# A layer of attention and eight experts on one core: two experts, not three, kept out of the adding scatters

**Profiler page.** How to read it: one execution, slowest core, us unless ns; L and a number is a source line. 1 busy time by engine, 2 the same in 40 slices (tenths; PEclk the granted TensorE clock), 3 DMA queues, 4 the chain that set the end, 5 groups by cost and what they waited for, 6 DMA issues and landing times.

```text
span 413.9 us, 5760 instructions
## 1 busy us (share of the span) xinstructions
PE 354.0 (86%) x1699; PEld 243.4 (59%) x1699; DVE 236.3 (57%) x867; ACT 149.5 (36%) x358; POOL 171.5 (41%) x259
## 2 busy tenths in 40 slices
PE   8999999999998992115989999999999999999800
PEld 6878886666776661002636758485767667474600
DVE  0776567576788998887856475623040404946140
ACT  2333332345676895431023041312213040956000
POOL 0040025001458897000531363607445367577772
PEclk9999999999999997555969999999999999999965
DMA  8864634600033555990120273606544369966220
GB/s 253 266 224 145 209 116 141 225 17 2 26 105 128 170 183 185 35 127 16 37 68 2 56 133 108 118 6 146 128 102 59 90 98 354 346 194 214 91 86 36
DMA packets 50400, 52.17 MB, mean 126 GB/s; under 512 B 12305, under 2 KB 43202, under 8 KB 50370
## 3 DMA queue, kind: packets, MB, share of 16 engines
q1 hardware_dynamic: 44418, 40.67, 34.5%
q0 software_dynamic: 5952, 11.15, 12.3%
HBM read 33.84 MB, written 17.96 MB: 125 GB/s over the span
## 4 chain that ended last, share of the span: by engine, by line
PE 56%; POOL 14%; DVE 14%; issue 7%; DMA 5%; ACT 1%; POOLq 0%; DVEq 0%; SPq 0%; ACTq 0%
PE ps L831 11%; PE ps L868 11%; PE ps L634 7%; PE ps L658 6%; PE ps L650 5%; PE ps L803 3%; PE ps L731 3%; POOL heads L1589 2%; DVE qexp L1107 2%; POOL rstd L1515 2%; DMA heads<-ysum,idx 2%; PE ps L744 2%; DMA ysum<-yb,idx 2%; DVE heads L1297 2%; PE ps L874 2%
## 5 line engine op out<-in xcount | busy, mean ns | idle before, releaser
L1557 POOL DMA_INDIRECT xg<-table,idx x32 | 32.3, 1008 | 82.1 <-DVE idx L1234 47.6
L1446 ACT ACTIVATE ht_all<-ps,bup_s 128x512 f32<-128x512 f32 x40 | 27.4, 684 | 90.0 <-PE ps L831 90.0
L1564 POOL DMA_INDIRECT ysum<-yb,idx x20 | 34.3, 1715 | 29.2 <-DVE yb L1266 24.6
L831 PE MATMUL ps<-xgt,wup_s 128*128 128x512 f32 x80 | 37.8, 629 | 0.1
L868 PE MATMUL ps<-ht_all 128*128 128x256 f32 x160 | 36.3, 382 | 0.0
L868 PE MATMUL ps<-wdn_s,ht_all 128*128 128x256 f32 x160 | 36.2, 381 | 0.0
L831 PE MATMUL ps<-xgt,ht_all 128*128 128x512 f32 x80 | 35.9, 600 | 0.0
L634 PE MATMUL ps<-wqkv_s,heads 128*128 128x264 f32 x128 | 33.7, 412 | 0.7 <-DMA heads<-xt 0.7
L744 PE MATMUL ps<-wp_s,turned 128*128 128x264 f32 x128 | 33.7, 385 | 0.0
L868 PEld LDWEIGHTS ps<-ht_all 128*128 128x128 f32 x160 | 29.8, 190 | 5.1 <-issue 1.4
L868 PEld LDWEIGHTS ps<-wdn_s,ht_all 128*128 128x128 f32 x160 | 29.8, 190 | 4.4 <-issue 0.7
(11 more groups left out here) (205 smaller groups left out, 667.8 us busy)
## 6 DMA issues: line engine op xcount, KB each, us to landing
h_all<-x SPq DMA_DIRECT2D x8, 512.0 KB, 5.3
ht_all<-xtq SPq DMA_DIRECT2D x8, 512.0 KB, 3.7
table<-x SPq DMA_DIRECT2D x32, 128.0 KB, 1.7
ysum<-x SPq DMA_DIRECT2D x32, 128.0 KB, 1.8
h_all<-ysum SPq DMA_DIRECT2D x8, 512.0 KB, 8.9
out<-h_all SPq DMA_DIRECT2D x8, 512.0 KB, 4.1
heads<-xt SPq DMA_DIRECT2D x7, 512.0 KB, 3.9
wdn_s<-wdn SPq DMA_DIRECT2D x4, 640.0 KB
```

What stands on the lines that cost most here:

```text
L831: mm = pe.matmul(ps[:, f % 2, :], wups[e // GS % 2][:, c, f * P:(f + 1) * P], xgt[:, c, :], start=(c == 0), stop=(c == C - 1))
L1446: act.activation(mid[:, f, :], ps[:, f % 2, :], ACT.Silu, bias=bup_s[:, e // GS, f:f + 1]).then_inc(s_mid, 1)
L1557: pool.indirect_dma_start(out=xg[:, e % 2, j, :], out_offset=None, in_=table[:, :], in_offset=bass.IndirectOffsetOnAxis(ap=idx[:, e, j:j + ...
L1564: pool.indirect_dma_start(out=ysum[:, :], out_offset=bass.IndirectOffsetOnAxis(ap=idx[:, e, j:j + 1], axis=0), in_=yb[:, j, :], in_offset= ...
```

**Starting point.**

| what | before |
|---|---|
| median of 3 runs | 415.73 us (414.55 to 416.31) |
| the profiled execution's own time | 415.69 us |
| its span in the trace | 413.9 us |
| TensorE busy, share of the span | 354.0 us, 86% |
| VectorE busy | 236.3 us, 57% |
| ScalarE busy | 149.5 us, 36% |
| GpSimd busy | 171.5 us, 41% |
| mean granted TensorE clock | 0.929 |
| chain that ended last, by engine | PE 56%, POOL 14%, DVE 14%, issue 7%, DMA 5% |

**Reference program.**

```python
# x: 4096 tokens x 256, float32; E = 8 experts, k = 512 tokens each, F = 682
Sm = softmax(xf @ Wr + br)
G_t, idx_t = top_k(Sm.T, k)
mid = silu(einsum('keh,ehf->kef', xf[idx], Wu) + bu)
out = einsum('kef,efh->keh', mid, W_down) + b_down
y = zeros_like(xf).at[idx].add(G[..., None] * out)
...
x = layernorm(x + y)
```

**Change tried.** One late expert fewer: experts 0 to 5 go through the adding scatters, experts 6 and 7 are late. An adding scatter now waits only for its own tile of 128 tokens. The bulk reads start behind expert 5's adding scatters. Expert 7's down weights are loaded ahead of the bulk reads, and the stores wait until all eight bulk reads have landed. ScalarE norms the rows of blocks 0 to 4 (8 rows ahead of expert 7's activations, then two between each), VectorE those of blocks 5 to 7. Expert 6's sum gets a buffer of its own, `y_first`, and its normed rows are made by VectorE. Semaphores are renamed to fit.

```diff
--- before.py
+++ after.py
@@ -62,7 +62,8 @@
 BITS = 30
 RB = 2
 ROUNDS = BITS // RB
-LATES = 3
+LATES = 2
+ACT_BLOCKS = 5
 LATE = E - LATES
 NORMS = NT + LATES * KT
 CROWS = 8
@@ -268,8 +269,8 @@
 
 
         y_late = early[:, 0:KT * D].rearrange("p (j d) -> p j d", j=KT)
-        y_sixth, y_last = (early[:, at * KT * D:(at + 1) * KT * D].rearrange("p (j d) -> p j d", j=KT) for at in (5, 6))
-        o_late = [early[:, at * KT * D:(at + 1) * KT * D].rearrange("p (j d) -> p j d", j=KT) for at in (1, 2, 4)]
+        y_first, y_last = (early[:, at * KT * D:(at + 1) * KT * D].rearrange("p (j d) -> p j d", j=KT) for at in (5, 6))
+        o_late = [early[:, at * KT * D:(at + 1) * KT * D].rearrange("p (j d) -> p j d", j=KT) for at in (1, 2)]
         stats = early[:, 3 * KT * D:4 * KT * D]
 
         fst = stats[:, 0:TB * 6].rearrange("p (t s) -> p t s", t=TB)
@@ -394,8 +395,7 @@
         s_fnm = sem("s_fnm")
         s_fin = sem("s_fin")
         s_fin_last = sem("s_fin_last")
-        s_fin_sixth = sem("s_fin_sixth")
-        s_fin_seventh = sem("s_fin_seventh")
+        s_fin_late = [sem(f"s_fin_late{k}") for k in range(LATES)]
         s_out = sem("s_out")
         s_late = sem("s_late")
 
@@ -585,7 +585,7 @@
             sp.wait_ge(s_qmm, C * NB)
             load_up(1)
             load_down(1)
-            for e in range(2, LATE + 2):
+            for e in range(2, E):
                 sp.wait_ge(s_dmm, KT * (e - 1))
                 load_down(e)
                 if e % GS == 0 and e // GS + 1 < G:
@@ -603,13 +603,13 @@
             sp.wait_ge(s_ybfree, LATE + 2)
             for b in range(NB):
                 load_rows(b)
-            sp.wait_ge(s_dmm, KT * (E - 2))
-            load_down(E - 1)
-            for b in range(NB - 2):
+            for b in range(NB):
+                sp.wait_ge(s_yin[b], 16)
+            for b in range(ACT_BLOCKS):
                 sp.wait_ge(s_fin, TB * (b + 1))
                 store_block(b)
-            for b in range(NB - 2, NB):
-                sp.wait_ge(s_fin_last, TB * (b - NB + 3))
+            for b in range(ACT_BLOCKS, NB):
+                sp.wait_ge(s_fin_last, TB * (b - ACT_BLOCKS + 1))
                 store_block(b)
             sp.wait_ge(s_late, 16 * LATES * KT)
 
@@ -1323,40 +1323,33 @@
                 for tile in range(TB * b, TB * (b + 1)):
                     centred(tile, h_all[:, tile, 0:D], h_all[:, tile, 0:D], s_fin_last)
 
-            spread(E - 1)
-            numbers(E - 1)
-            gates(LATE + 1)
             dve.wait_ge(s_add, 16 * KT * LATE)
-            block_moments(0)
+            for b in range(3):
+                block_moments(b)
+            gates(E - 1)
             dve.wait_ge(s_ylate, 16 * KT)
+            for j in range(KT // 2):
+                late_sum(LATE, j, y_first)
+            block_moments(3)
+            for j in range(KT // 2, KT):
+                late_sum(LATE, j, y_first)
+            for b in range(4, NB):
+                block_moments(b)
+            for b in range(ACT_BLOCKS, NB):
+                centred_block(b)
+            dve.wait_ge(s_y, KT * E - 2)
+            moments(NT, lambda t: y_first[:, t, :], KT)
             for j in range(KT):
-                late_sum(LATE, j, yb)
-                if j == 1:
-                    block_moments(1)
-            for b in range(2, NB):
-                block_moments(b)
-            dve.wait_ge(s_y, KT * (LATE + 1) + 2)
-            moments(NT, lambda t: yb[:, t, :], KT)
-            for b in range(NB - 2, NB):
-                centred_block(b)
-
-            gates(E - 1)
+                centred(NT + j, o_late[0][:, j, :], y_first[:, j, :], s_fin_late[0])
+
             dve.wait_ge(s_ylate, 2 * 16 * KT)
-            for j in range(KT):
-                late_sum(LATE + 1, j, y_sixth)
-            dve.wait_ge(s_y, KT * (LATE + 2) + 2)
-            moments(NT + KT, lambda t: y_sixth[:, t, :], KT)
-            for j in range(KT):
-                centred(NT + KT + j, o_late[1][:, j, :], y_sixth[:, j, :], s_fin_sixth)
-
-            dve.wait_ge(s_ylate, 3 * 16 * KT)
             for pair in range(KT // 2):
                 for j in (2 * pair, 2 * pair + 1):
                     late_sum(E - 1, j, y_last)
                 dve.wait_ge(s_y, KT * (E - 1) + 2 + 2 * pair + 2)
-                moments(NT + 2 * KT + 2 * pair, lambda t: y_last[:, 2 * pair + t, :], 2)
+                moments(NT + KT + 2 * pair, lambda t: y_last[:, 2 * pair + t, :], 2)
                 for j in (2 * pair, 2 * pair + 1):
-                    centred(NT + 2 * KT + j, o_late[2][:, j, :], y_last[:, j, :], s_fin_seventh)
+                    centred(NT + KT + j, o_late[1][:, j, :], y_last[:, j, :], s_fin_late[1])
 
         @block.scalar
         def _(act):
@@ -1462,28 +1455,19 @@
 
             def normed(tile, out_, in_):
 
-                act.wait_ge(s_fnm, tile + 1 if tile < NT else tile + 1 - 2 * TB)
+                act.wait_ge(s_fnm, tile + 1)
                 act.activation(out_, in_, ACT.Identity, bias=fnm[:, tile:tile + 1], scale=frs[:, tile:tile + 1]).then_inc(s_fin, 1)
 
             def normed_row(tile):
                 normed(tile, h_all[:, tile, 0:D], h_all[:, tile, 0:D])
 
             expert(LATE)
-            for tile in range(TB):
-                normed_row(tile)
-
-            for f in range(FT - 1):
-                up(LATE + 1, f)
-                for tile in range(TB + 2 * f, TB + 2 * f + 2):
-                    normed_row(tile)
-            up(LATE + 1, FT - 1)
-            turn(E - 1)
-            for tile in range(TB + 2 * (FT - 1), NT - 2 * TB):
+            for tile in range(2 * TB):
                 normed_row(tile)
             for f in range(FT):
                 up(E - 1, f)
-                if f < KT:
-                    normed(NT + f, o_late[0][:, f, :], yb[:, f, :])
+                for tile in range(2 * TB + 2 * f, 2 * TB + 2 * f + 2):
+                    normed_row(tile)
 
         @block.gpsimd
         def _(pool):
@@ -1559,8 +1543,8 @@
 
             def add_rows(e):
 
-                pool.wait_ge(s_y, KT * e + (KT + 2))
                 for j in range(KT):
+                    pool.wait_ge(s_y, KT * e + (j + 3))
                     pool.indirect_dma_start(out=ysum[:, :], out_offset=bass.IndirectOffsetOnAxis(ap=idx[:, e, j:j + 1], axis=0),
                                             in_=yb[:, j, :], in_offset=None, compute_op=ALU.add).then_inc(s_add, 16)
 
@@ -1596,45 +1580,36 @@
                 pool.indirect_dma_start(out=ysum[:, :], out_offset=bass.IndirectOffsetOnAxis(ap=idx[:, e, j:j + 1], axis=0),
                                         in_=y[:, j, :], in_offset=None).then_inc(s_into, 16)
 
-            def late_out(e, j, done):
-
-                pool.wait_ge(done, j + 1 if e > LATE else NT - 2 * TB + j + 1)
+            def late_out(e, j):
+
+                pool.wait_ge(s_fin_late[e - LATE], j + 1)
                 pool.indirect_dma_start(out=out[:, :], out_offset=bass.IndirectOffsetOnAxis(ap=idx[:, e, j:j + 1], axis=0),
                                         in_=o_late[e - LATE][:, j, :], in_offset=None).then_inc(s_late, 16)
 
             pool.wait_ge(s_ybfree, LATE + 2)
             late_rows(0)
-            gather(E - 1)
             for b in range(4):
                 factors(b * TB, TB)
 
             for b in range(NB):
                 pool.wait_ge(s_yin[b], 16)
             for j in range(KT):
-                into(LATE, j, yb)
-            factors(4 * TB, 2 * TB)
+                into(LATE, j, y_first)
+            factors(4 * TB, TB)
+            factors(5 * TB, TB, False)
+            factors(6 * TB, 2 * TB, False)
             pool.wait_ge(s_into, 16 * KT)
             late_rows(1)
-            factors(6 * TB, 2 * TB, False)
-            factors(NT, KT)
-
-            for j in range(KT):
-                into(LATE + 1, j, y_sixth)
-            factors(NT + KT, KT, False)
+            factors(NT, KT, False)
             pool.wait_ge(s_out, 16 * NB)
             for j in range(KT):
-                late_out(LATE, j, s_fin)
-            pool.wait_ge(s_into, 2 * 16 * KT)
-            late_rows(2)
-            pool.wait_ge(s_late, 16 * KT)
-            for j in range(KT):
-                late_out(LATE + 1, j, s_fin_sixth)
+                late_out(LATE, j)
             for pair in range(KT // 2):
-                factors(NT + 2 * KT + 2 * pair, 2, False)
+                factors(NT + KT + 2 * pair, 2, False)
                 if pair == 0:
-                    pool.wait_ge(s_late, 2 * 16 * KT)
+                    pool.wait_ge(s_late, 16 * KT)
                 for j in (2 * pair, 2 * pair + 1):
-                    late_out(E - 1, j, s_fin_seventh)
+                    late_out(E - 1, j)
 
 
 def kernel(L0_attn_H, L0_attn_W_qkv, L0_attn_b_qkv, L0_attn_W_proj, L0_attn_b_proj, L0_attn_gamma, L0_attn_beta,
```

**Forecast.** TensorE was taken to bound the kernel until 391.6 us, then GpSimd's queue; with its last scatters 1.9 us earlier, 415.73 - 1.9 = 413.8 us, 8 times in 10 between 410.5 and 417.8.

**Effect.** New time over old: 1.0057, so slower.

The changed kernel took 417.52 us in the median (413.36 to 421.13, 20 runs) where the kernel before took 415.45 us (412.94 to 420.1, 20 runs). The ratio is 1.0057, with a 95% interval of 1.0039 to 1.0074: slower by 0.6%, about 2.4 us.

What follows compares the result with a forecast made beforehand.

Steps and rivals of the forecast that it cites:

- the new last wait: GpSimd's wait for all bulk stores: four leave between 383 and 387 us, 4.1 us each to land, ending near 390.5.
- the landing of expert 5's last adding scatter: Ahead of the bulk reads: the last adding scatter, put at about 353.4 us, takes 3.75 us to land.
- the way from the first bulk read to the landing of the last store: Reads, norms and stores: reads begin at about 357.1 us, the last store is in DRAM near 390.5.
- TensorE's work left alone: TensorE bounds the kernel until 391.6 us, where expert 7's down products end; the change does not alter its work.
- The bulk reads begin at 357.1 us: Behind expert 5's adding scatters: products end at 350.4, last scatter about 353.4, 3.75 us to land; reads were at 338.9.
- Expert 6's sums scattered back from 373 to 378 us: On GpSimd's queue, after expert 6's gathered rows arrive near 367.7 us: its sums are scattered back at 373 to 378.
- Expert 7's rows in SBUF near 389 us: Gather of the last late expert, behind expert 6's scatter back: rows arrive near 389 us, 6 us earlier than before.
- The last scatter to `out` at 403.9 us: End of GpSimd's queue: expert 7's second pair goes at 402.5 and 403.9 us, 1.9 us ahead of 404.4 and 405.75.
- The way to the other side: Bulk reads slow beside gather; norms and stores slip 5 us, landing near 395.5; about 418.8 us. Slower by over 0.5%: 0.20.

**Why the prediction was wrong.**

The prediction was 413.8 us, a gain of 1.9 us; measured was a loss of 0.6%, about 2.4 us. It named the new last wait, the one for the bulk stores, rightly; two terms of its sum on the way there were too small. The first is the landing of expert 5's last adding scatter, taken as 3.75 us and measured as 6.89. The second is the way from the first bulk read to the landing of the last store, taken as 33.4 us (357.1 to 390.5) and measured as 36.1 (359.3 to 395.4). Counted from the end of expert 5's products the last scatter to `out` began 4.5 us later than forecast, at 58.0 us and not 53.5, where the kernel before has 55.3; the two terms make 5.6 us, and 1.1 us came back behind the stores' landing.

The main cause of the measured outcome is this: with six experts added, the bulk reads of `ysum` wait for expert 5's adding scatters, all norming and storing waits for the reads, and GpSimd's last scatters wait for the last store, which landed at 395.4 us. With expert 5's scatters left out the reads started 8.3 us earlier, the last scatter 3.9 us earlier, and the ratio to before was 0.994. The part that makes the kernel slower than before is that these adding scatters are under way beside the load of expert 7's down weights, which stands ahead of the reads: the last of them then takes 6.9 us to land and not 3.7. With only this load put back behind the reads the last scatter to `out` began 3.1 us earlier, and the kernel had a ratio to before of 0.995 (0.992 to 0.9985), where the change as made has 1.006. Taking away the third late expert brought no gain that a run shows: the waits by tile alone (an adding scatter waits only for its own tile and not for all four), put into the kernel before, gave 0.995 (0.991 to 0.9995) as well.

- TensorE's work left alone: right. Its last product ends at 391.4 us against 391.6, after a wait of 0.7 us for ScalarE that was not foreseen.
- The bulk reads begin at 357.1 us: they began at 359.3. The scatter was issued in its forecast place (2.7 us behind the product, 3.0 forecast) and took 6.89 us to land and not 3.75. The 3.75 us come from a scatter in another place: in before a weight load also stands beside the adding scatters (issued from 327.7 to 328.9 us), but all four scatters start behind the last product, and the last is issued at 335.1 us, 7.5 us behind it, when that load is nearly through (2 packets of SyncE's queue from 336 to 337, 24 from 333 to 334). With waits by tile it is issued beside the load. In the kernel before with these waits alone it took 7.1 us to land.
- Expert 6's sums scattered back from 373 to 378 us: it was 377.3 to 382.1. That is 18.0 us behind the first read and not 15.9. GpSimd waits there for all eight reads, and the last landed at 376.4, 17.1 us behind the first issue. The prediction worked this term out from no row; the page's median of 8.9 us to landing is that of the middle of a queue, and the last read took 11.2 us from its issue, in both kernels.
- Expert 7's rows in SBUF near 389 us, 6 us earlier than before: its sums began at 395.75 us, against 395.3 in before, so nothing was gained. The gather was issued 2.4 us earlier and took 5.5 us beside the stores, where it had taken 2.7 us alone.
- The new last wait, for the bulk stores: right, and it was the one that counts. With the stores of three blocks left out the last scatter began 2.2 us earlier, counted from expert 5's products. The wait's end was put at 390.5 us, though the last store at 387 and 4.1 us to land make 391.1; it came at 395.4. The last four stores were issued from 386.65 to 389.03 us and not from 383 to 387, and the last took 6.4 us and not 4.1, behind three others.
- The last scatter to `out` at 403.9 us: it began at 407.7. From the landing of the stores on, the prediction had 13.4 us and the trace 12.3, so what made it late lies wholly ahead of that landing.
- The way to the other side that it named (reads take longer, stores land near 395.5 us, 418.8 us in all) came out in its numbers, stores at 395.4 and 417.5 us in all, but not in its reason: the reads took no longer than in before (17.1 us from the first issue to the last landing, about 18.5 in before). 2.2 us of the delay came ahead of the reads and 2.7 between them and the stores' landing, in GpSimd's scatters back, its factors and the last four stores.
- Neither the hold of the stores nor the waits by tile are the cost by themselves: with the stores no longer held until all reads have landed the ratio was 1.0054, the same; the waits by tile alone, in the kernel before, made it no slower (0.9952). With both undone, and the split of blocks between ScalarE and VectorE as before, the kernel was slowest (1.0133), though its last adding scatter landed in 4.1 us: it was issued later, and the reads began 11.0 us behind expert 5's products. So the slow landing is not all that late reads cost.

**What to carry to other kernels.**

Taking a round off the busiest queue isn't a gain by itself: ask which transfer all later work hangs on, and add up the chain from it, with the landing of the last transfer in a queue and not the median one. When a scatter's landing starts such a chain, look at what else is put on the DMA engines in the microseconds around it: here the scatter landed 5 us after the large part of a load had drained. A landing time read in one place need not hold in another: with the waits by tile put into the kernel before, its last adding scatter was issued 4.8 us earlier, beside the load, and landed only about 1.4 us earlier. Move such a load to where nothing waits for it, here behind the bulk reads.

**What the runs showed of the hardware that was not expected.**

Work on what looks like one DMA engine of the sixteen went with a late landing of a whole transfer. Behind the large part of the weight load of the changed kernel, the mean DMA share is 0.06 to 0.07, one sixteenth, for 3 us at 10 to 19 GB/s, while the adding scatter has not landed: 29 packets of the load's queue and 18 of the scatter's, 3.2% and 3.4% of the 16 engines' time. Without the load beside it the scatter lands 3.2 us sooner. With no scatter in flight (184 to 186 us) the same load ends at a share of 0.07 and 22 to 23 GB/s. The weight load has two pieces of 43 rows of 1 KB beside its 128-partition part, and its queue moved 75 packets between 354 and 359 us. That it is these pieces that the one engine works off was not shown by a run of its own, since the whole load was moved. The Trainium skill, in the page "DMA: Bandwidth & Descriptors", section "Why a DMA increments its semaphore by 16 and not by 1", states that such a copy is spread over the largest number of engines up to 16 that divides both outer dimensions. By that rule of the Trainium skill 43 rows go to one engine, and the trace agrees with its share of one sixteenth. The same page of the Trainium skill, in the section "Anatomy of one DMA — SWDGE (gpsimd) path", takes the movement of data as bytes over 436 GB/s, for transfers that GpSimd issues (the weight load is SyncE's). An estimate from these two places of the Trainium skill is 436/16 = 27 GB/s for one engine; the trace has 22 to 23 GB/s where the end of the load stands alone, and 10 to 19 GB/s beside the scatter.

TensorE's clock fell after one wait. In the kernel with the number of late experts lowered and the other parts of the change undone (but for the place of the weight load), TensorE waited 2.85 us for ScalarE in front of its last pair, and the granted clock was lower during the products behind that wait; timeline and windows of that kernel:

```profile
388.58 0.87 PE L872 MATMUL ps<-ht_all 43*128 43x256 f32 x4 [2.85 <-ACT ht_all L1441]
389.38 6.06 PE L866 MATMUL ps<-ht_all 128*128 128x256 f32 x20
```

```profile
380.00:388.60 8.60, 5.75 (x31) 4.15 (x30) 4.38 (x24) 2.86 (x7) 7.32 (x8) 1.00 0.46 161
388.60:390.00 1.40, 1.40 (x6) 0.81 (x7) 1.40 (x5) 1.40 (x3) 1.10 (x2) 0.64 0.02 6
390.00:392.00 2.00, 2.00 (x6) 1.64 (x5) 2.00 (x8) 1.61 (x4) 1.59 (x2) 0.50 0.91 297
```

Twenty products took 6.06 us there and 4.58 us in the changed kernel, where the wait was 0.72 us and the clock stayed at 1.00; 0.50 is the lower of its two levels, 1.2 of 2.4 GHz. The 1.5 us did not set the end of that kernel, since the stores landed later still.
